# Value products issued ahead of mask and score products in a local attention step

### What is the reference?

```
sim  = einsum('bhwid,bhwjd->bhwij', bq, bk)          # window x (window before + own)
sim  = where(mask, -max, sim)
attn = softmax(sim, axis=-1)
out  = einsum('bhwij,bhwjd->bhwid', attn, bv)
x    = x + out @ wo ; then a GELU-gated MLP with layer norm
```

### Which lines change?

Within one turn of TensorE's loop, the value products of step n-3 are issued first, and the mask and score products of step n and the transposes of step n-2 behind them. No instruction is added or taken away, and no wait is changed; the loops of the other engines are as before.

```diff
                 for n in range(STEPS + LAG):
+                    if n >= LAG:
+                        values(n - LAG)
                     if n < STEPS:
                         scores(n)
                     if TURN <= n < STEPS + TURN:
                         turn_p(n - TURN)
-                    if n >= LAG:
-                        values(n - LAG)
                     if n % 8 in STEP_SLOTS:
                         next(aside, None)
```

### What did one profiled run look like?

One profiled execution on the slowest core, in us unless ns is written; L12 is line 12 of the kernel. 1 busy time (PEld: TensorE's weight loads), 2 busy tenths in 40 slices (PEclk: granted clock), 3 DMA queues, 4 the chain that ended last, 5 costly groups with the idle time before them and its releaser, 6 DMA issues.

```text
span 3824.0 us, 47863 instructions
## 1 busy us (share of the span) xinstructions
PE 3248.7 (85%) x15664; PEld 1734.1 (45%) x15664; DVE 2071.6 (54%) x4981; ACT 1877.6 (49%) x3937; POOL 853.6 (22%) x804
## 2 busy tenths in 40 slices
PE   3588897988979899788987889888898888979897
PEld 1244454544535445454454444444444544535444
DVE  3247465564556555465554746547465564654554
ACT  2236454474545645355553655436454374543443
POOL 0003131131302213032230312203131131302231
PEclk7698999989999899989999899998999989999999
DMA  1000000100001000100001000010000100000000
GB/s 48 0 28 1 23 1 1 34 1 23 1 1 35 1 23 1 34 1 18 6 1 34 1 17 6 1 34 1 23 1 1 34 1 23 1 1 28 18 6 6
DMA packets 24533, 49.69 MB, mean 13 GB/s; under 512 B 3280, under 2 KB 19792, under 8 KB 21968
## 3 DMA queue, kind: packets, MB, share of 16 engines
q1 hardware_dynamic: 24272, 46.41, 3.6%
HBM read 42.21 MB, written 4.19 MB: 12 GB/s over the span
## 4 chain that ended last, share of the span: by engine, by line
PE 63%; DVE 15%; ACT 15%; issue 5%; POOL 2%; DMA 0%; ACTq 0%; DVEq 0%; SPq 0%; POOLq 0%
PE ps L526 10%; PE ps L327 10%; PE ps L476 6%; PE ps L572 5%; PE ps L585 5%; PE ps L557 3%; ACT p_win L672 3%; PE ps L628 3%; PE ps L601 3%; DVE top_s L1229 3%; PE ps L532 2%; PE ps L521 2%; PE ps L488 2%; PE ps L333 2%; PE ps L634 2%
## 5 line engine op out<-in xcount | busy, mean ns | idle before, releaser
L672 ACT ACTIVATE p_win<-ps,neg_top,rn_q 128x192 f32<-128x192 f32 x1024 | 513.6, 507 | 529.4 <-DVE neg_top L1233 526.7
L1339 POOL TENSOR_TENSOR p_win<-p_win,rden 128x384 f32<-128x384 f32 x512 | 436.5, 853 | 944.8 <-DVE rden L1246 944.8
L1329 POOL TENSOR_TENSOR big<-work 128x512 f32<-128x512 f32 x128 | 162.7, 1271 | 1724.2 <-DVE work L1217 1723.9
L526 PE MATMUL ps<-h_s,layer_w 128*128 128x512 f32 x1024 | 489.0, 601 | 4.0 <-ACT h_s L672 4.0
L1229 DVE TENSOR_REDUCE top_s<-ps 128x2 f32<-128x384 f32 x512 | 284.5, 556 | 322.8 <-PE ps L557 318.4
L572 PE MATMUL ps<-const,p_win 128*128 128x128 f32 x1920 | 332.4, 295 | 129.9 <-ACT work L672 89.7
L1217 DVE SCALAR_TENSOR_TENSOR work<-ps,lvec,rotary_table 128x512 f32<-128x512 f32 x512 | 359.8, 742 | 19.5 <-PE ps L526 5.3
L585 PE MATMUL ps<-work,v_win 128*64 128x128 f32 x3840 | 335.2, 292 | 20.4 <-DVE ff L1251 20.4
L557 PE MATMUL ps<-big 64*128 64x192 f32 x2048 | 334.2, 406 | 0.0
L572 PEld LDWEIGHTS ps<-const,p_win 128*128 128x128 f32 x1920 | 210.0, 146 | 264.3 <-POOL p_win L1339 188.7
L526 PEld LDWEIGHTS ps<-h_s,layer_w 128*128 128x128 f32 x1024 | 185.7, 191 | 203.1 <-issue 195.8
(11 more groups left out here) (208 smaller groups left out, 4970.0 us busy)
## 6 DMA issues: line engine op xcount, KB each, us to landing
layer_w<-in_layers SPq DMA_DIRECT2D x16, 1536.0 KB, 7.2
mlp_w<-in_mlps SPq DMA_DIRECT2D x16, 533.0 KB, 5.4
x_in<-in_x SPq DMA_DIRECT2D x8, 512.0 KB, 4.6
out<-work SPq DMA_DIRECT2D x8, 512.0 KB, 3.7
rotary_table<-in_table SPq DMA_DIRECT2D x1, 2048.0 KB, 10.3
front_w<-in_front SPq DMA_DIRECT2D x1, 1408.0 KB, 5.7
work<-in_mask SPq DMA_DIRECT2D x1, 256.0 KB, 10.4
lvec<-in_lvecs SPq DMA_DIRECT2D x16, 6.5 KB, 5.5
```

The lines of the kernel that those rows point to most:

```text
L526: mm(ps[:, kind, :], wqk[:, kind, hp, :], cols, start=True, stop=True).then_inc(qk4_ps.sem, 1)
L672: return nc.scalar.activation(out, in_, func, **more)
L1339: add(p, p, rden[:, (n - 1) % 4, :].rearrange("p (e u) -> p e u", u=1).broadcast_to((P, 2, KEYS)), ALU.mult).then_inc(p_norm.sem, 1)
```

### How fast was the old version?

| | before |
|---|---|
| median of 3 runs | 3829.16 us (3826.71 to 3830.13) |
| profiled execution, time | 3825.78 us |
| profiled execution, span | 3824.0 us |
| TensorE busy | 3248.7 us (85%) |
| VectorE busy | 2071.6 us (54%) |
| ScalarE busy | 1877.6 us (49%) |
| GpSimd busy | 853.6 us (22%) |
| chain that ended last | TensorE 63%, VectorE 15%, ScalarE 15%, issue 5%, GpSimd 2% |
| mean granted TensorE clock | 0.922 of full speed |

### Faster or slower?

The kernel now needs 21.2% more time.

| | before | after |
|---|---|---|
| median | 3827.93 us (4 runs, 3823.04 to 3830.13) | 4638.90 us (4 runs, 4622.38 to 4651.74) |
| profiled execution, time | 3825.78 us | 4651.74 us |
| profiled execution, span | 3824.0 us | 4649.9 us |
| TensorE busy | 3248.7 us (85%) | 3632.7 us (78%) |
| mean granted TensorE clock | 0.922 | 0.813 |

The changed kernel takes 1.2118 times as long (95% interval 1.207 to 1.2167), 811 us more. A local attention stage is counted from its first mask product to its last value product. The stages grew by 830 us in the profiled executions, and the rest of the kernel stayed where it was.

A forecast was written before the change was run, and what follows sets the result against it. Local attention was taken as bounded by TensorE's issue order and, every second step, the loop of scores, row maximum, exponentials and ScalarE's copy. 3829 + 78 + 390 = 4297, about 4300 us; range 4210 to 4440 us.

The forecast's parts named there:

- the wait that it was built on: Local attention steps: value products need the copy of transposes TensorE only just issued, now ahead of the scores that covered it.
- products at full speed throughout: Local attention steps: value products, mask and scores together take 1.41 us, behind the restart in even and odd steps.
- a sentence on what might go above the range: Local attention stages: TensorE idles more, and should its granted clock fall there, the time goes above 4440 us; no size given.
- The size of the order's own cost: Two local attention steps: 2.59 + 1.41 + 1.65 + 1.41 = 7.06 us, 2.43 us more than 4.63 us.
- Last entry: Last batch entry's two layers: 32 pairs of steps, 78 us more.
- Other 14 layers: Layers with recurrent-block pieces: four steps take 3.9 us more, 14 x 8 groups give 438 us, taken as 390 us.
- the even step's stall swallows a piece of the recurrent block: Other 14 layers: after the transposes, a piece fits into the even stall, 0.63 + 1.92 against 2.59 us.
- A term that was incomplete: Odd step: VectorE's copy of transposes ends 1.51 us after the scores' end; with 0.14 us to restart, 1.65 us.
- The counter-case: Local attention: copy ready in time, value products fill the scores' waits, 256 x 0.3 = 77 us saved, 3752 us; faster 0.02.

### Why was the prediction wrong?

**The outcome.** 4300 us were predicted, 4210 to 4440 us as the range, and 4638.9 us were measured. The direction was right, and so was the wait that it was built on, value products that wait for the copy of transposes just issued. What the sum left out was the granted clock of TensorE, which fell in the stalls' wake. The growth was forecast at 471 us and was 811 us.

**The main cause.** A step is the work on one pair of heads and 128 queries, and a stage the 32 steps of one layer; ScalarE copies the transposes of even steps out of PSUM, VectorE those of odd ones. The value products of a step need a copy of transposes that TensorE issued last in the turn before, and a place in PSUM that VectorE frees late in its turn, by its copy of the output of the value products before. Put ahead of the scores, they stop TensorE while nothing is issued that could cover those copies: in even steps they start 2.50 us after the end of the last scores, in odd steps 1.82 us, and two steps take 7.30 instead of 4.63 us at full clock. These stalls in turn brought TensorE's clock down to half for much of the time, which made the products longer too. By the estimate below the first part is about 460 us and the second about 370 us of the 830 us by which the local attention stages grew in the profiled executions.

That the order is at the root is shown by one swap: with the value products of the same step behind the scores and ahead of the transposes, so that the scores cover the copy, the kernel took 3807 us, against 4639 us with the two the other way round. Taking the change back in two parts agrees. With value products one step later the kernel took 4237 us, and with VectorE's output copy moved ahead of its row maximum as well, 3831 us against 3828 us before; that last kernel has the order of before again, but for the place of the pieces of the next batch entry's recurrent block.

**The step that failed: products at full speed throughout.** The sum took value products, mask and scores as 1.41 us, from rows at full clock, in every step, and left the granted clock to a sentence on what might go above the range. It fell: in the last entry's stages from 0.91 to 0.58 and 0.60, over all 16 stages from 0.92 to 0.70 (mean of the granted clock of each stage, weighted with its length). At half clock value products, mask and scores take 1.13 + 0.43 + 0.94 = 2.50 us, and two steps 9.65 instead of 7.30 us. Of the 2.35 us between the two, 0.30 us come from the odd step, where VectorE's copy waits for transposes that have grown from 0.59 to 1.06 us. When four extra products behind each step's transposes, whose results nobody reads, filled the stalls, the clock came back to 0.96 and the kernel took 4428 us, 211 us less, though it did more work. As the extra products can only add time to the other work, 211 us is a lower bound for what the clock cost. An estimate of the whole, from the profiled executions: a stage of the last entry took 119.5 us with the clock restored and 144.3 us (mean of 146.0 and 142.5) without, 25 us. The other 14 stages averaged 92.9 us before, 142.9 us after and 130.5 us with the stalls filled; in the last of these, each of a stage's 8 pieces of the next batch entry's recurrent block (1.92 us of products) stands beside extra products, and the two exceed the even step's stall by 0.59 + 1.30 + 1.92 - 2.50 = 1.31 us, which leaves about 120 us, and 23 us for the clock. 2 x 25 + 14 x 23 is about 370 us of the 830 us by which the stages grew.

**The size of the order's own cost came close.** Two steps were forecast to grow by 2.43 us and grew by 2.67 us at full clock. Last entry: 78 us predicted, 2 x (119.5 - 79.0) = 81 us measured with the clock restored. Other 14 layers: 390 us predicted, 14 x (120 - 92.9) = 380 us by the estimate above. The prediction took it that the even step's stall swallows a piece of the recurrent block of 1.92 us; the 120 us, about a stage without pieces, fit that, but they come from the same assumption, so it is not shown by itself. And luck had a part: the working gave 438 us for these layers, and taking it down to 390 us was a judgement without a sum.

**A term that was incomplete.** The odd step was taken as a restart 1.65 us after the scores' end, by VectorE's copy of the transposes alone. It is 1.82 us: the value products also wait for the output copy of the step before, which VectorE does behind that copy and which ends 0.21 us after it. In the other direction, TensorE restarts 0.04 us after ScalarE's copy where 0.14 us was assumed. Together with value products of 0.66 us after a stall (0.59 us without one), two steps came to 7.30 instead of 7.06 us. The same second wait shows its weight when the first is taken away: with value products one step later and nothing else changed, the kernel still took 4237 us.

**The counter-case.** The way to the other side was that the copy is ready after all and value products fill waits of the scores (3752 us). It did not happen; VectorE now idles 1279 us ahead of the row maximum for the scores, where it was 318 us.

**The clock.** At full clock TensorE stood idle for 1.2 us in the odd step and 1.9 us in the even one, and was busy 4.09 of 7.30 us (before: 3.99 of 4.6 us). In the last entry the clock went back and forth between 0.5 and 1.0, and for 20 us from 4500 us it was 0.50 throughout.

The Trainium skill, "TensorE: Matmul & The Clock Gate", section "A second HAM failure mode: psum-queue depth-cycling", tells of a kernel where TensorE idles briefly between groups of products so often that its clock swings between the half and the full rate. This case's trace agrees: the granted clock is 1.00 in one stretch of two steps and 0.50 in another, and the means lie between. The prediction's sum held no such swing.

The Trainium skill, "TensorE: Matmul & The Clock Gate", section "Architectural detail: the array is 16× 32×32, not 1× 128×128", under "Engine queue depths", states that VectorE's queue is strictly first in, first out. The trace agrees: the output copy of 0.2 us waits behind a row maximum and a copy of 0.69 us that it has nothing to do with.

### What carries over to other kernels?

In a software pipeline the head of one turn is the end of the turn before. So write the engine's order out over two turns before judging a move: here "value products first" left value products right ahead of scores, as they were, and only made them those of the step whose transposes had just been issued.

Over in-order engines, ask of each block not only whether its step number is behind enough, but what was issued between its producer and itself: a block that waits for a copy of what its own engine issued last must have independent work in front of it. List all of its waits, also the one for the place that it writes to, and look where in the other engine's turn each of them is released; removing one only shows the next. And when a change opens regular stalls on TensorE, price its products at half clock as well and put that time into the range, even where the single stalls look short; here the longest one ahead of value products was 2.3 us.

### What was not expected of the hardware?

The granted clock fell to 0.50 (1.2 GHz) in a loop whose stalls were 1.2 and 1.9 us (the longest single one ahead of value products 2.3 us), with about 2.1 us of products between the stalls, and stayed there for 31 us on end in the stretch below. At half clock the stalls were shorter, 1.1 and 1.5 us, and TensorE was busy 7.07 of 9.60 us. The windows view of the changed kernel over that stretch:

```profile
4460.50:4491.20 30.70, 22.03 (x107) 12.09 (x105) 9.33 (x31) 10.65 (x36) 5.04 (x7) 0.50 0.00 1
```

And products whose results nobody reads made the changed kernel 211 us faster: with them TensorE was busy 108 of 119.5 us in a stage of the last entry, at a mean granted clock of 0.96.
